# Two-layer attention in a sixteen-graph network: attention weights turned in 32x32 blocks on VectorE, values as small products, no idle-filling matmuls, a new order of the lanes

### Which function is being tuned?

```python
def _graph_mha(x, adj_mask, Wq, bq, Wk, bk, Wv, bv):
    q = (x @ Wq + bq).reshape(B, N, N_HEADS, d)      # B = 16, N = 512, 4 heads, d = 32
    k = (x @ Wk + bk).reshape(B, N, N_HEADS, d)
    v = (x @ Wv + bv).reshape(B, N, N_HEADS, d)
    scores = jnp.einsum('bqhd,bkhd->bhqk', q, k) * (1.0 / d ** 0.5)
    scores = jnp.where(adj_mask[:, None, :, :], scores, NEG_INF)
    attn = jax.nn.softmax(scores, axis=-1)
    return jnp.einsum('bhqk,bkhd->bqhd', attn, v).reshape(B, N, Hd)
h0 = _graph_mha(nodes_embed, adj_mask, Wq0, bq0, Wk0, bk0, Wv0, bv0)
x1 = jnp.concatenate((nodes_embed, h0), axis=-1)
h1 = _graph_mha(x1, adj_mask, Wq1, bq1, Wk1, bk1, Wv1, bv1)
x2 = jnp.concatenate((x1, h1), axis=-1)
out = jax.nn.relu(x2 @ Wout + bout)
```

### Which lines change?

The transposes of TensorE and the copies out of PSUM are removed. VectorE turns each 128x512 block of weights in place in 32x32 blocks (512 such operations in all), and the product with the values is cut into products of 32 rows by 32 columns with 128 moving columns (8,192 in place of 2,048 larger ones), at all sixteen positions of the array. Because a block of keys then has to meet the values of another row group, DMA writes the values at three shifted row positions (eight transfers for each layer and graph). The weights of all 16 blocks are held until all are turned. All digits are gone from TensorE's strings, and all strings of letters are new.

```diff
-    weights_T(g, h), turned(layer, n, g), TURN_BANKS, turn_bank(g, n), a ring of 8 probabilities
+        def weights_of(g, h):
+            if h == AH - 1:
+                return AF[g][:, :, :].rearrange("p t n -> p (t n)")
+            return cut(g, G3_P + h * T * N, T * N)
+        def probabilities(g, n):
+            return weights_of(g, n % AH)[:, tile(n // AH, N)]
+        def shifted_values(g, shift):
+            if shift == 1:
+                return [(XN[g][:, :, 0:D], slice(0, T))]
+            if shift == 2:
+                return [(cut(g, G3_H + N, N).rearrange("p (t d) -> p t d", t=T), slice(0, T))]
+            return [(cut(g, G3_VR, (T - 1) * D).rearrange("p (t d) -> p t d", t=T - 1), slice(0, T - 1)),
+                    (cut(g, G3_Q, D).rearrange("p (t d) -> p t d", t=1), slice(T - 1, T))]
@@ stores(g), on the DMA-issuing engine @@
+                    for layer in range(2):
+                        yield
+                        sp.wait_ge(*done("att_psum", g, layer * T))
+                        for shift in range(1, BLOCKS):
+                            at = AD * shift
+                            for to, tiles in shifted_values(g, shift):
+                                whole = cut(g, G3_V, N).rearrange("p (t d) -> p t d", t=T)[:, tiles, :]
+                                sp.dma_start(to[0:P - at], whole[at:P]).then_inc(s[f"vr_ready{g % LANES}"], 16)
+                                sp.dma_start(to[P - at:P], whole[0:at]).then_inc(s[f"vr_ready{g % LANES}"], 16)
@@ TensorE @@
-                def g3_turn(g, layer, n):
...
-                    for j in range(T):
-                        last = pe.transpose(turn_bank(g, n)[:, tile(j)], probabilities(g, layer, n)[:, tile(j)], ident)
-                def g3_values(g, layer, pair):
...
-                        for h in range(AH):
-                            last = mm(LP[4][h * AD:(h + 1) * AD, 0:2 * P], cut(g, G3_V + j * D, D)[:, tile(h, AD)],
-                                      weights_T(g, h)[:, tile(j, 2 * P)], start=j == 0, stop=j == T - 1, tile_position=(0, h * AD))
+                def g3_values(g, layer):
+                    yield
+                    pe.wait_ge(*done("att_turned", g, (layer + 1) * T * AH - 1))
+                    pe.wait_ge(*done("vr_ready", g, 128 * (layer + 1) - 1))
+                    for t in range(T):
+                        if t:
+                            yield
+                        for shift in range(BLOCKS):
+                            values = values_at(g, shift, t)
+                            for i in range(BLOCKS):
+                                rows, j = slice(i * AD, (i + 1) * AD), t * BLOCKS + (i + shift) % BLOCKS
+                                for h in range(AH):
+                                    moving = weights_of(g, h).rearrange("p (q n) -> p q n", q=T)[rows, :, tile(j, AD)]
+                                    last = mm(LP[i][h * AD:(h + 1) * AD, 0:P], values[rows, tile(h, AD)], moving,
+                                              start=t == 0 and shift == 0, stop=t == T - 1 and shift == BLOCKS - 1,
+                                              tile_position=(i * AD, h * AD))
@@ g3(g) on TensorE, each layer @@
-                        yield from g3_scores(g, layer, 0)
-                        yield from g3_scores(g, layer, 1)
-                        for n in range(T * AH):
-                            yield from g3_turn(g, layer, n)
-                            if n % AH == AH // 2 and n // AH + 2 < T:
-                                yield from g3_scores(g, layer, n // AH + 2)
-                            if n % (2 * AH) == 2 * AH - 1:
-                                yield from g3_values(g, layer, n // (2 * AH))
+                        for q in range(T):
+                            yield from g3_scores(g, layer, q)
+                        yield from g3_values(g, layer)
@@ ScalarE: g3_turned is gone, the gather comes once a layer @@
+                def g3_gather(g, layer):
+                    out = cut(g, G3_H + layer * N, N).rearrange("p (q i n) -> p q i n", q=T, i=BLOCKS)
+                    for i in range(BLOCKS):
...
+                        last = f(out[:, :, i, :], lp(i, P).rearrange("p (q n) -> p q n", q=T), ACT.Copy)
@@ VectorE: the copy out of PSUM is gone; the new g3_turned runs in a fourth lane "t" @@
-                    v.tensor_copy(pt[:, :, tile(n // AH % 2)], turn_bank(g, n)[:, :].rearrange("p (j n) -> p j n", j=T)).then_inc(s["pT_dve"], 1)
+                def g3_turned(g):
+                    for k in range(2 * T * AH):
+                        yield
+                        v.wait_ge(*done("att_p", g, k))
+                        p = probabilities(g, k % (T * AH))
+                        v.transpose(p, p).then_inc(s["att_turned"], 1)
-                lanes_run(DVE_TURNS, ((g0,), (f0, g1, f1, g2), (f2, g3, f3)), prepare)
+                lanes_run(DVE_TURNS, ((g0,), (f0, g1, f1, g2), (f2, g3, f3), (g3_turned,)), prepare)
```

More of the change, by code:

```diff
@@ L40 @@
 AH, AD = 4, 32
+BLOCKS = P // 32
 FH = 512
@@ L78 @@
 SP_TURNS = (
[L79 to L83, removed]
+    ("aelal"),
+    ("lle"),
+    ("lallle"),
+    ("lallelll"),
+    ("ll"),
 )
 PE_TURNS = (
[L86 to L108, removed]
+    ("pppaapaaaapaapaaaaapaaaaaapapaaaaaaaaaaaaaaeeeee"),
@@ new lines @@
+    ("eaeaeeeeeeaeeeeeeaeeeeeeeaeeeeeeaeeeeeeaeeeeeaeeeeeeeaeeeeeaaeeeeaeeaeaaaaeaaeeeaeeeeaaeeeeeaeaeeaeaaeaeeeeeae"
+     "aeaeeeaeeaeeeeeeeeaeeeeeelllllleeleleallaeelalallaelellaelleaallaeeeaalleeelellelelleeeeeelllleaeeeeeaeelelele"
+     "leeleeeeleleleeeeeelaeeeeeaaalaeeeeaeeealaaeaeleaeeeeeaallllalllleeeealeealeaeeleeeleeeeaellelleellleleaeeeell"
+     "llalleaeeeleeleeeelllllll"),
+    ("lllllealeleaallalaelllllealllaaeallellleleeeeeleleeeeeeaeeeeleeleeeeleeleeeeeeaeeeeeaeeeeeelllleaeeeeelaaaalee"
+     "eelleeelaalaeelaaeeleeeeeeeeaelllleellllealaaaelealeeeeelaeaeaeeellllaelllleaeeeelllllleeaeeleeleeeelllllll"),
@@ L109 @@
+    ("llleelleellellellleleelelleeeleleeeeelleeeleelleellleeeeeeleleeeelleeeeeeeeelllleeelelleleeeelleeeeeeeleeleeee"
+     "eelllllleleeeleleeeleeleeeeeleeeeelllelelllleeeelllleeeeleleelleeelllllllllll"),
+    ("llllllllllllllllllllllllllllllllllllllllllllllllllllllllllllllllllllll"),
 )
 ACT_TURNS = (
-    ("aaaaapaaaaaaaaaaeeeeeeeeea"),
-    ("eeeaeeeeeeeaeeaeaeaeeeeaeeeeeeeeeeaeaaeaeaeeeeeeeeaeeeeeaaellllllllallealllleeeelllllllleaeeeeeeleaeeeleaeeele"
-     "aelllallllllelelellleaeleleeeeeeleelelllallallleleallllalllellellllleelleelelaelllllleleeleeaalllelelllll"),
@@ L114 @@
[L114 to L118, removed]
+    ("apaaaaaaaaaaaaaaeeeeeeaeee"),
+    ("aeeeeeeeeeeeeeaaaeaeaeeeeeeeeeeeeaeeaaeeaeaeeeeeeeaeeaeeaeelllllllealeelealllleleeeellllalllleaeaeeleeaeeeleee"
+     "alellllelaelelleeaeeaelleeelleaeeaellllllelelllelellelealeellelellllleeelleealalelellllll"),
@@ L119 @@
+    ("llllalallllleeeeellllllalleeeeeeeeeelaeeeeaeeaealeeleeelllleaeelleeelleelelaelllllealeeellaelealllleelelllelll"
+     "lllealleeeeallallelellllll"),
+    ("llleeeellllllleeeelellelelllleeeeeleeeeelelllllelelelleeleeleeleeleeellellellelellelleeelellelelllllellleeeell"
+     "lelellllllllllllll"),
+    ("llllllllllllllllllllllllllllllllllllllllllllllllllllllll"),
 )
 DVE_TURNS = (
[L121 to L131, removed]
@@ L132 @@
-    ("llllllllllllllllllllllllllllllllllllllllllllllllllllllllllllllllllllllllllllllllllllllllllllllllllllllllllllll"
-     "llllllll"),
+    ("aaaaaaaaapaaaaaaaapappaapppppapaappaaa"),
+    ("aeeeaeaeaeeaeaeeaeeeeeaepeaeeeeeepaeeeeaapeaeeeeaeaeeeeeeaaeaeeeeeeaeaaeeeeeeeeeeeeeeeeaeeeeeaeaeeeeeaaaeeeeea"
+     "eaaeeeeellleleeaeaeeeealllllllllaelelealllleleeelaeeealalealellllllaaellaellllleleelleellleleleleeateltlltlaee"
+     "laleetlaleaealltttlllllttltltetltttteeeeeeellalleleelleeleeleleletelleetellelelttltttllltllelleteltetttetttaee"
+     "eaeellelllaleeeeala"),
@@ new lines @@
+    ("ellallealaeeeeelllllaeleaeeeaaalallllllllllelelllllelaleeeelleleellelelaaeeeleleeallellaaelleeeeeeeealleelleel"
+     "lleettllltllaltattllllletltattllllleleeeletetaeatttteeeeeeeeeelleellllleetlllellelttlltlltlteaelellellteltttel"
+     "ltttttteaaeaeellelllaleeeela"),
+    ("lellaleleeeeellllleeleeellelllellllelelellllleeeeeeeeelelllellllllelleellllleleeelleleelellletlltllltleelleelt"
+     "lelletttttltllllltttlettteeeeeeelleeeleeeelelleleelleetleelelltttltlltlteleelleltletlltelltttttteeeeellllleeee"
+     "lelllellleeeeellll"),
@@ L134 @@
+    ("llllllllllllllllllllllllllllllllllllllllllltlllllltttltlllltlttlllltlltttlttttllllllltltllllltttlllllttltlllll"
+     "ttlttlttttllllllllllllll"),
 )
@@ L136 @@
     ("aeaeeee"),
-    ("eeeelealllllllellllllllllllleellllllelelleelllllllle"),
-    ("llalelllllllellllllllllllellelllelleleellllllllle"),
-    ("llelllllllelllllllllllllellllelellleeelll"),
+    ("eeeeleallllllelllllllllllllleelleleellelllllllllllle"),
+    ("llalelllellllllllllllllelleeellellellllllllllllle"),
+    ("llellllelllllllllllllllleeeelllelelllllll"),
```

(119 more changed lines are left out.)

### Where does the old version spend its time?

The page is one execution under the profiler, slowest core; times in us unless marked ns, Lnnn a source line. Parts: engine busy times, 40 slices in busy tenths (PEclk is TensorE's granted clock), DMA queues, the critical chain, the costliest instruction groups (busy, mean ns, idle before and its releaser), DMA issues.

```text
span 3147.3 us, 59446 instructions
## 1 busy us (share of the span) xinstructions
PE 3047.3 (97%) x23003; PEld 2126.0 (68%) x23034; DVE 2202.2 (70%) x7047; ACT 1670.7 (53%) x3346; POOL 653.2 (21%) x788
## 2 busy tenths in 40 slices
PE   8999999999999999999999999999999999999999
PEld 5676676666667676666767666676666766667776
DVE  3466767767677776767777677776777777676654
ACT  1335546554665646456464655645465465545534
POOL 0011303113131221213122130312313031121312
PEclk9999999999999999999999999999999999999999
DMA  3000000000000000000000000000000000000000
GB/s 127 18 8 15 1 24 1 25 1 5 21 1 24 1 11 14 1 24 1 24 1 11 15 1 24 1 25 1 4 21 1 24 1 8 1 5 5 2 8 5
DMA packets 28761, 40.48 MB, mean 13 GB/s; under 512 B 1344, under 2 KB 17728, under 8 KB 28224
## 3 DMA queue, kind: packets, MB, share of 16 engines
q1 hardware_dynamic: 28480, 36.67, 3.6%
HBM read 28.28 MB, written 4.19 MB: 10 GB/s over the span
## 4 chain that ended last, share of the span: by engine, by line
PE 68%; DVE 16%; ACT 11%; issue 3%; POOL 2%; another core or an unknown queue 0%; DVEq 0%
PE ps L455 55%; ACT scratch L1096 8%; PE ps L933 6%; DVE scratch L1922 3%; DVE scratch L1424 3%; PE ps L1088 2%; DVE scratch L1418 2%; DVE xn L1421 2%; PE ps L462 2%; DVE stats L1436 1%; ACT L1096 1%; POOL rstd L2131 1%; PE ps L599 1%; ACT adjf L1096 1%; DVE x_in_ln L1421 1%
## 5 line engine op out<-in xcount | busy, mean ns | idle before, releaser
L1096 ACT ACTIVATE scratch<-scratch 128x512 f32<-128x512 f32 (+4 forms) x832 | 569.3, 691 | 132.7 <-DVE scratch L1922 108.2
L455 PE MATMUL ps<-scratch 128*128 128x128 f32 (+6 forms) x4608 | 533.7, 378 | 10.2 <-DVE scratch L1814 5.4
L455 PEld LDWEIGHTS ps<-weights_sb,scratch 128*128 128x128 f32 (+3 forms) x3840 | 451.9, 182 | 131.6 <-issue 104.3
L2153 POOL TENSOR_SCALAR scratch<-scratch 128x512 f32<-128x512 f32 x512 | 362.1, 723 | 759.3 <-DVE scratch L1929 758.6
L455 PE MATMUL ps<-weights_sb,scratch 128*128 128x128 f32 (+3 forms) x3840 | 492.5, 276 | 3.2 <-DVE scratch L1576 2.8
L1096 ACT ACTIVATE scratch<-ps,weights_sb 128x512 f32<-128x512 f32 x368 | 253.2, 688 | 410.0 <-PE ps L455 409.8
L455 PE MATMUL ps<-xT,weights_sb 128*128 128x512 f32 x864 | 439.6, 603 | 2.6 <-DVE scratch L1814 0.4
L455 PEld LDWEIGHTS ps<-scratch 128*128 128x128 f32 (+5 forms) x4608 | 333.9, 159 | 146.6 <-issue 71.0
L1922 DVE CUSTOM_DVE_ANT_0 scratch<-ps,nomask 128x512 f32<-128x512 f32 x512 | 333.3, 682 | 24.7 <-PE ps L455 24.7
L933 PEld LDWEIGHTS ps<-weights_sb,scratch 128*128 128x128 f32 x2048 | 226.1, 141 | 173.8 <-issue 126.5
L2131 POOL TENSOR_TENSOR rstd<-ve,minus_half 128x4 f32<-128x4 f32 x112 | 125.0, 1117 | 936.1 <-DVE ve L1421 936.1
(11 more groups left out here) (174 smaller groups left out, 4613.1 us busy)
## 6 DMA issues: line engine op xcount, KB each, us to landing
adj<-adj SPq DMA_DIRECT2D x16, 1024.0 KB, 5.4
weights_sb<-weights SPq DMA_DIRECT2D x1, 4605.0 KB, 21.7
x_in<-x SPq DMA_DIRECT2D x16, 256.0 KB, 3.1
scratch<-scratch SPq DMA_DIRECT2D x32, 128.0 KB, 2.3
out<-x SPq DMA_DIRECT2D x16, 256.0 KB, 2.3
scratch<-raw SPq DMA_DIRECT2D x1, 1645.0 KB, 11.3
weights_sb<-weights SPq DMA_DIRECT2D x1, 499.0 KB, 5.5
scratch<-raw SPq DMA_DIRECT2D x1, 384.0 KB, 4.3
```

The costliest lines, as they stand in the source:

```text
L455: return pe.matmul(o, lhsT, rhs, start=start, stop=stop, **k)
L1096: return act.activation(o, a, func, **k)
L2153: pool.tensor_scalar(p, p, cut(g, G3_RI + n, 1), 1.0, ALU.mult, ALU.mult).then_inc(s["att_p"], 1)
```

### How long did it take before?

| | before |
|---|---|
| time, median of 3 runs (lowest to highest) | 3149.33 us (3148.76 to 3149.38) |
| span of the profiled execution | 3147.3 us |
| TensorE matmuls busy | 3047.3 us, 97% |
| TensorE weight loads busy | 2126.0 us, 68% |
| VectorE busy | 2202.2 us, 70% |
| ScalarE busy | 1670.7 us, 53% |
| GpSimd busy | 653.2 us, 21% |
| granted TensorE clock | 1.00 in each of ten stretches over the span |

### What was expected?

TensorE was taken as the bound: 3047 less 837 leaves 2210 us, plus 350 for small products is about 2560, and 8% waits give 2785, taken as 2790 us. Range 2670 to 2960, 8 times in 10.

### Did it help?

The edit cost 16.0% of the run time.

The changed kernel takes 3655.47 us (median of 4 runs, 3647.51 to 3660.96) against 3149.36 us before: a ratio of 1.160, with a 95% interval of 1.159 to 1.162. It is 506 us slower. The profiled execution has a span of 3645.7 us and a mean granted TensorE clock of 0.871.

The account below looks back on a forecast made before the run.

Parts of the forecast that it names:

- 8,192 small products at 43 ns each, 350 us: Value products on TensorE: issue of load and product taken as the limit, 43 ns each, adding 350 us.
- 837 us leave TensorE, 2210 stay: TensorE: transposes 305, value products 127 and 127, fillers 279 us leave, 837 of 3047 us; 2210 remain.
- the granted clock stays 1.00: TensorE: granted clock 1.00 in the middle before; the 2790 us sum has no term for a lower clock.
- a weak rival: Ramp and end: without fillers the clock falls, adding hardly 350 us; no own chance, slower overall 0.09.
- TensorE waits 8% of the span: Whole kernel: value products wait for all sixteen turns and the transfers, so 2560 / 0.92 = 2785 us.
- TensorE bounded the kernel before: Middle of the kernel before: TensorE busy 485.5 of 500 us at clock 1.00, VectorE 366.
- a turn on VectorE costs as much as a copy: VectorE: 512 turns near 0.69 us each, 353 us, against 176 us of copies lost; VectorE at 2380.
- The rival for a slower kernel: Small products hardly overlap: 134 ns each, 1,100 us, with waits of 60 about 3370 us; slower overall 0.09.

### Why was the prediction wrong?

The forecast was 2790 us, from 2560 us of TensorE work and 8% of waits; the kernel took 3655 us against 3149.

**The main cause of the slowdown is the form of the value products.** With the changed kernel's 8,192 small products (32 rows) made 2,048 large ones (128 rows) and nothing else changed, it took 3281 us in place of 3655. The small ones hold TensorE for 428 us (297 busy, 130 idle inside them), the large ones for 135. What the change took away, transposes and old products, had been 384 us end to end, so this trade frees nothing at all. With that gain eaten, what else came stands in full: the missing fillers (products that do no work of the network), the lower clock and longer waits. Fillers put back into the changed kernel brought 130 us, and both edits together brought 461 of the 506 us.

**Why they are dear.** The small products are bound by their number: with a quarter of the columns each, they still held TensorE for 397 us, and the kernel took 3625. The trace shows one 16 KB packet of instructions for each 64 products, every 3.8 us in the layer looked at, and a stop of about 1 to 2 us under "issue" each time. That loading the instructions is what holds it, and not the decoding of them, was not isolated. The Trainium skill, "Runtime: NRT & Kernel Launch", section "Instruction fetch mechanics", says that instructions are refilled in blocks of 16 KiB, or 256 of them, and that crossing from one block to the next costs little that is not hidden. The trace agrees with the size of the block; in these products TensorE stops once in each block after the first of a layer, for 115 us in all.

**Where the forecast missed, by size.** The forecast's terms against the trace laid end to end, where each moment is counted once:

| us | forecast | measured | difference |
|---|---|---|---|
| waits outside the small products | 230 | 536 | +306 |
| what a lower clock adds to the other work | 0 | 265 | +265 |
| TensorE work that stays, at full clock | 2210 | 2418 | +208 |
| small products with the idle time inside | 350 | 428 | +78 |
| sum | 2790 | 3646 | +856 |

So the forecast did price the small products, and missed them by less than it missed the waits, the clock and the work that stays. Of the waits, 12 us are before TensorE's first matmul and after its last.

**Step "8,192 small products at 43 ns each, 350 us": the size was off, and its parts more than the sum.** The 43 ns came from a row that counts records, and a float32 product is two records, as could be seen before: the code issues 512 score products and the row counts 1,024. Counted alike the step would have said 16,384 times 43, or 705 us. The small products overlapped more than the products of that row: 18 ns a record busy. But no idle time inside was foreseen, and 130 us came: 115 in the breaks, and 15 in two waits for the last turn. That 350 lies near 428 is luck: one error halved the count, and the other took the cost of one too high. By the Trainium skill, "TensorE: Matmul & The Clock Gate", section "Measured speedup vs the span model", each further tile adds about 4 ns to one product's length. With this trace's 289 ns for an undisturbed one, that gives an estimate of 349 ns for sixteen and 357 us for all records, more than the 297 us busy and less than the 428 us with the idle time.

**Step "837 us leave TensorE, 2210 stay": mis-sized.** Two groups of value products were added, 127 and 127 us, that ran at the same moments; together they were 122 us end to end. The transposes and fillers, too, ran in part while others did. Transposes (262), values (122) and fillers (246) were 630 us, and 2418 us stayed, not 2210. The forecast said that the fillers are worth less than they are busy, but its sum took them off in full and left it to the 8% of waits.

**Step "the granted clock stays 1.00": missed.** That it might fall was named only as a weak rival, for the two ends. It was 0.87, and 517 us of the other work ran at half clock, which costs about 259 us by half of that and 265 by the time of the same work before. TensorE had stood idle before it fell, in the middle of the kernel: it did nothing for 8.3 us up to the transposition at 1629.7 us, and the granted clock was 1.00 between 1620 and 1624 us and 0.51 between 1624 and 1628. Part of this is the missing fillers: put back into the changed kernel they bring 130 us (3526 us, clock 0.946), and taken out of the kernel before they cost 52 us (3204 against 3151). That they are worth more after the change because there is more idle time for them to cover is likely, but not shown.

**Step "TensorE waits 8% of the span": missed, and the largest term.** It waited 654 us of 3646, or 18%. Outside the products that is 524 us, against 87 before, where 246 us of fillers stood in further waits. Like against like, the changed kernel has about 235 us more: with no fillers in either kernel it is 524 against 292 us, and with fillers in both, waits and fillers are 572 against 333. So these waits do not come from the clock. Nor do they come from VectorE's time for the turns: with turns of 32 columns VectorE lost 228 us and the kernel took 3651, and the value products' own wait for the last turn is 15 us in all. They are waits for chains over VectorE, ScalarE and GpSimd. The largest is from the end of one stage through the layernorm to the next stage's transposition: 8.3 us in one case, 219 us in all against 16 before, and against 101 before without fillers. Of the 219 us, 113 stand at the fourth stage, where the kernel before had none with or without fillers; the 79 us at the sixth stage had been there before, hidden by fillers.

Why the chains are less well covered is not shown. A likely reading is this: before, the attention gave TensorE 512 pieces of transposition, and in those stretches they could fill such gaps; now it has only scores, and then 13 us of products in one lump that need all sixteen turns. With large products and fillers together the kernel took 3194 us: the 262 us of transposes are gone, and 248 us of waits and fillers have come. How much of that is the new order of the lanes and how much the shape of the attention was not separated; no kernel had one without the other.

**What held:** TensorE bounded the kernel before; a turn on VectorE costs as much as a copy (0.68 us), VectorE came to 2372 us where 2380 were forecast, and the transfers of the values are no wait in the list. **The rival for a slower kernel** named the products, at 134 ns each, 1,100 us, and a time of 3370; it had the right part and the right side, but their cost was 428 us, and waits and clock made the rest. Its 134 ns, too, was the price of a record and not of a product.

### What carries over to other kernels?

Before counting products, settle what a record is: compare a row's count with the loops, and never add the busy times of groups that run at once. Cutting a product into many small ones can move the limit from columns to instructions; price it by the number of instructions and by the idle time between them. Small work that an engine can do at any time, even work that looks wasteful, can also fill waits and hold the clock, so count what will stand in its place before taking it away. And compare waits only between kernels that both have fillers or both have none.

### What did the runs show of the hardware?

- In a dense run, 64 float32 products of 32 rows by 32 columns, with the break behind them, took 3.67 us on average when they streamed 128 columns (57 stretches, 3.45 to 4.03 us) and 3.61 us with 32 columns (62 stretches). With 128 columns it was 3.58 us at a granted clock of 1.00 and 3.69 us at 0.50.
- A run of such products broke once in each 16 KB of instructions after the first, for 0.64 to 2.13 us; in three breaks of one layer it was 1.86, 1.15 and 0.93 us.
- A float32 matmul stands in the trace as two records, a float32 transpose as one.
- A float32 128x512 turn in 32x32 blocks on VectorE takes 683 ns in place, as much as the masking (679) of the same size.
- In the kernel before, taking 246 us of fillers out of TensorE's stream cost 52 us (3204 against 3151); the granted clock fell from 1.00 to 0.96.
